# Half-head norms from TensorE sums, and scores ahead of the scatter in the first half slot

### Which function is being tuned?

```python
q = (hidden_states @ Wq.T + bq).reshape(b, s, H, QD)          # H = 8, QD = 64
mu = jnp.mean(q, axis=-1, keepdims=True)
var = jnp.mean((q - mu) ** 2, axis=-1, keepdims=True)
q = (q - mu) / jnp.sqrt(var + 1e-05) * ln_g + ln_b
q0, q1 = (q[..., :HALF], q[..., HALF:])                       # HALF = 32
s0 = jnp.einsum('bshq,eq->bshe', _l2norm(q0), _l2norm(keys0)) # 64 keys each
s1 = jnp.einsum('bshq,eq->bshe', _l2norm(q1), _l2norm(keys1))
sc0, ix0 = jax.lax.top_k(s0, K)                               # K = 16
...
```

### What was edited?

With r the power of the head's variance, the sum of squares of a half head of `q_1` is written as r^2 A + 2 r B + C. A is the sum of the squared centred query times the squared gain, made by TensorE with four more columns in `half_c`; B comes from TensorE as `x2T` times `wgb`, plus a bias row; C is a constant of the bias. VectorE takes both sums out of PSUM in one operation (40 columns instead of 8), GpSimd puts the terms together in four operations, VectorE takes the maximum with 1e-24. ScalarE's second square and VectorE's reduction of it are gone. Two loads of `ln_g` as a column and the constants are made in the set-up. In the first half slot TensorE's `scores` stand ahead of `scatter`, and ScalarE's `score_units` ahead of `scattered`.

```diff
@@ GpSimd
+            head_sums = q_ss[:, 0:24].rearrange("p (c x) -> p c x", x=6)
+
+            def half_norms(t0):
+                rs = q_rs[:, :].unsqueeze(2).broadcast_to([P, H, 2])
+                gp.wait_ge(F["rq"], t0 + 1)
+                G.tensor_tensor(q_un[:, :, :].rearrange("p (c j) s -> p c j s", j=2),
+                                head_sums[:, :, 2:6].rearrange("p c (j s) -> p c j s", s=2),
+                                q_rs[:, :].rearrange("p (c j) -> p c j", j=2).unsqueeze(3).broadcast_to([P, 4, 2, 2]),
+                                ALU.mult).then_inc(F["un1"], 1)
+                gp.wait_ge(F["un1"], t0 + 1)
+                G.tensor_tensor(q_un[:, :, :], q_un[:, :, :], q_ss[:, 24:24 + HS].rearrange("p (h s) -> p h s", s=2),
+                                ALU.add).then_inc(F["un2"], 1)
+                gp.wait_ge(F["un2"], t0 + 1)
+                G.tensor_tensor(q_un[:, :, :], q_un[:, :, :], rs, ALU.mult).then_inc(F["un3"], 1)
+                gp.wait_ge(F["un3"], t0 + 1)
+                G.tensor_tensor(q_un[:, :, :], q_un[:, :, :], b_norm[:, :, :], ALU.add).then_inc(F["un4"], 1)
...
             def unit_halves(t0):
-                gp.wait_ge(F["ss2"], t0 + 1)
+                gp.wait_ge(F["un"], t0 + 1)
...
                 if q_on:
                     deviation(t0)
-                if q_on:
+                    half_norms(t0)
                     shifted(t0)
@@ VectorE
             def query_squares(t0, bank=pM):
                 dv.wait_ge(F["ssp"], t0 + 1)
-                V.tensor_scalar(q_ss[:, :], bank[:, 384:384 + H], EPS, None, ALU.add).then_inc(F["ss"], 1)
-
-            def half_squares(t0):
-                dv.wait_ge(F["sq2"], t0 + 1)
-                V.tensor_reduce(q_t2[:, :], q_sq2[:, :, :], AX, ALU.add).then_inc(F["t3"], 1)
-                dv.wait_ge(F["t3"], t0 + 1)
-                V.tensor_scalar(q_ss2[:, :], q_t2[:, :], 1e-24, None, ALU.max).then_inc(F["ss2"], 1)
+                dv.wait_ge(F["un4"], t0)
+                V.tensor_tensor(q_ss[:, :], bank[:, 384:384 + 24 + HS], sums_c[:, :], ALU.add).then_inc(F["ss"], 1)
+
+            def half_norms(t0):
+                dv.wait_ge(F["un4"], t0 + 1)
+                V.tensor_scalar(q_ss2[:, :], q_un[:, :, :].rearrange("p h s -> p (h s)"), 1e-24, None,
+                                ALU.max).then_inc(F["un"], 1)
@@ VectorE, set-up
+            V.tensor_tensor(b_two[:, :], b_sb[:, :], b_sb[:, :], ALU.add)
+            V.tensor_tensor(b_sq[:, :], b_sb[:, :], b_sb[:, :], ALU.mult)
+            dv.wait_ge(other_loads, 16 * len(OTHER_LOADS))
+            for n in range(4):
+                V.tensor_tensor(half_c[32 * n:32 * n + 32, 2 + n:3 + n], g_col[32 * n:32 * n + 32, :],
+                                g_col[32 * n:32 * n + 32, :], ALU.mult).then_inc(setup_g, 1)
+            dv.wait_ge(setup_g, 4)
+            V.tensor_tensor(q_1[0:1, :, :], bqg, b_two[0:1, :].unsqueeze(1).broadcast_to([1, H, DH]), ALU.mult)
+            V.tensor_tensor(q_r[:, :, :], wqg[:, :, :], b_two[:, :].unsqueeze(1).broadcast_to([D, H, DH]),
+                            ALU.mult).then_inc(setup_g, 1)
             att_norms(1)
             att_token(1)
+            dv.wait_ge(setup_g, 5)
+            V.tensor_reduce(rows[:, BGB:ROWS], q_1[0:1, :, :].rearrange("p h (s d) -> p (h s) d", d=HALF), AX,
+                            ALU.add).then_inc(setup_t, 1)
+            V.tensor_reduce(b_half[:, :], b_sq[:, :].rearrange("p (s d) -> p s d", d=HALF), AX, ALU.add)
+            V.tensor_reduce(wgb[:, :], q_r[:, :, :].rearrange("p h (s d) -> p (h s) d", d=HALF), AX,
+                            ALU.add).then_inc(setup_g, 1)
+            dv.wait_ge(setup_g, 6)
+            V.tensor_copy(b_norm[:, :, :], b_half[:, :].unsqueeze(1).broadcast_to([P, H, 2]))
+            split(15, BGB, ROWS)
             query_squares(0)
@@ TensorE
-            def query_sums(t0, bank=pM):
+            def query_sums(k, t0, bank=pM):
+                pe.wait_ge(row_parts, 3)
+                pe.wait_ge(F["ss"], t0)
+                T.matmul(bank[:, 408:408 + HS], x2T[k][:, :], wgb[:, :], start=True, stop=False)
+                row_bias(bank[:, 408:408 + HS], BGB, HS)
                 pe.wait_ge(F["sq"], t0 + 1)
-                pe.wait_ge(F["ss"], t0)
                 for c in range(4):
-                    last = T.matmul(bank[:, 384 + 2 * c:386 + 2 * c], q_sq[:, c, :], half_c[:, :], start=True, stop=True)
+                    last = T.matmul(bank[:, 384 + 6 * c:390 + 6 * c], q_sq[:, c, :], half_c[:, :], start=True, stop=True)
...
-                if sc_on and q_on and k == 0:
-                    scatter(ts)
                 if late_on:
                     if q_on:
                         pe.wait_ge(F["qr"], t0 + 1)
                     scores(t1)
+                if sc_on and q_on and k == 0:
+                    scatter(ts)
@@ ScalarE
-            def half_squares(t0):
-                ac.wait_ge(F["q1"], t0 + 1)
-                C.activation(q_sq2[:, :, :].rearrange("p l d -> p (l d)"),
-                             q_1[:, :, :].rearrange("p h d -> p (h d)"), ACT.Square).then_inc(F["sq2"], 1)
...
-                if q_on:
-                    half_squares(t0)
-                if sc_on and q_on and k == 0:
-                    scattered(ts)
                 if sc_on and q_on and k == 1:
                     low_rows(ts)
...
                 if late_on:
                     score_units(kk, t1)
+                if sc_on and q_on and k == 0:
+                    scattered(ts)
```

More of the change, by code:

```diff
@@ L52, in tower_program @@
     BQG, BLG, BOUT = 0, INNER, INNER + HM
-    ROWS = BOUT + D
+    BGB = BOUT + D
+    ROWS = BGB + HS
     ctx = ExitStack()
@@ L72, in tower_program @@
         bqcT = sb("bqcT", [P, 4])
-        half_c = sb("half_c", [P, 2])
+        half_c = sb("half_c", [P, 6])
+        g_col = sb("g_col", [P, 1])
+        b_two = sb("b_two", [P, DH])
+        b_sq = sb("b_sq", [P, DH])
+        b_half = sb("b_half", [P, 2])
+        b_norm = sb("b_norm", [P, H, 2])
+        wgb = sb("wgb", [D, HS])
+        sums_c = sb("sums_c", [P, 24 + HS])
         rest = sb("rest", [1, 2, ROWS])
@@ L157, in tower_program @@
         q_sq = sb("q_sq", [P, 4, P])
-        q_ss = sb("q_ss", [P, H])
+        q_ss = sb("q_ss", [P, 24 + HS])
+        q_un = sb("q_un", [P, H, 2])
+        q_ss2 = sb("q_ss2", [P, HS])
         q_rs = sb("q_rs", [P, H])
@@ L161, in tower_program @@
         q_1 = sb("q_1", [P, H, DH])
-        q_sq2 = sb("q_sq2", [P, HS, HALF])
-        q_ss2 = sb("q_ss2", [P, HS])
-        q_t2 = sb("q_t2", [P, HS])
         q_rn = sb("q_rn", [P, HS])
@@ L209, in tower_program @@
         ids_in = sem("ids_in"); gathered0 = sem("gathered0"); gathered1 = sem("gathered1"); gathered = sem("gathered"); gathered2 = sem("gathered2")
-        logit_weight = sem("logit_weight"); row_parts = sem("row_parts")
+        logit_weight = sem("logit_weight"); row_parts = sem("row_parts"); setup_g = sem("setup_g")
         pc = sem("pc"); setup_v = sem("setup_v"); setup_p = sem("setup_p"); setup_t = sem("setup_t")
@@ L218, in tower_program @@
             "st", "mv", "t", "rs", "x2", "x2Tp", "x2T", "qc", "q", "inner", "ssp", "sq", "gate", "ss", "t2", "rq", "qr", "q1",
-            "sq2", "ss2", "t3", "rn", "qn", "qnTp", "qnT", "sc", "y")}
+            "un1", "un2", "un3", "un4", "un", "rn", "qn", "qnTp", "qnT", "sc", "y")}
         S = {n: sem("s_" + n + "_done") for n in (
@@ L230, in tower_program @@
             (wx_sb[:, :, :], wx.rearrange("(h d) i -> d h i", d=DH)), (wsT_sb[:, :], wsT), (bxT_sb[:, :], bxT),
-            (bsl_sb[:, :], bslice), (temp_sb[:, :], temperature.partition_broadcast(P)), (rows[:, BOUT:ROWS], bout)]
+            (bsl_sb[:, :], bslice), (temp_sb[:, :], temperature.partition_broadcast(P)), (rows[:, BOUT:BGB], bout)]
         QUERY_LOADS = [
@@ L239, in tower_program @@
             (bfx_sb[:, 1, :], bfx.rearrange("p (h d) -> (p h) d", d=DH)),
-            (downT_sb[:, :], downT), (up_sb[:, :], up[0:E, :])]
+            (downT_sb[:, :], downT), (up_sb[:, :], up[0:E, :]),
+            (g_col[0:DH, :], ln_g.rearrange("o d -> d o")), (g_col[DH:P, :], ln_g.rearrange("o d -> d o"))]
         FIRST, LAST = -1, BATCHES + 2
@@ L369, in att_deviation @@
                 G.tensor_tensor(a_rs[:, tiles], a_rs[:, tiles], mhalf_c[:, tiles], ALU.pow).then_inc(A["rs"], 1)
+            head_sums = q_ss[:, 0:24].rearrange("p (c x) -> p c x", x=6)
[13 more added lines that the diff above has]
+                G.tensor_tensor(q_un[:, :, :], q_un[:, :, :], b_norm[:, :, :], ALU.add).then_inc(F["un4"], 1)
             def deviation(t0):
                 gp.wait_ge(F["ss"], t0 + 1)
-                G.tensor_tensor(q_rs[:, :], q_ss[:, :], mhalf_c[:, 0:H], ALU.pow).then_inc(F["rq"], 1)
+                G.tensor_tensor(q_rs[:, :].rearrange("p (c j) -> p c j", j=2), head_sums[:, :, 0:2],
+                                mhalf_c[:, 0:H].rearrange("p (c j) -> p c j", j=2), ALU.pow).then_inc(F["rq"], 1)
```

(31 more changed lines are left out.)

### What did one profiled run look like?

How to read it: one execution, slowest core, us unless ns; L and a number is a source line. 1 busy time by engine, 2 the same in 40 slices (tenths; PEclk the granted TensorE clock), 3 DMA queues, 4 the chain that set the end, 5 groups by cost and what they waited for, 6 DMA issues and landing times.

```text
span 418.3 us, 8369 instructions
## 1 busy us (share of the span) xinstructions
PE 284.7 (68%) x2678; PEld 213.4 (51%) x2683; DVE 327.9 (78%) x1452; ACT 180.9 (43%) x392; POOL 281.9 (67%) x316
## 2 busy tenths in 40 slices
PE   0978787885676877688767877887787664632451
PEld 0655554554455655566555655665566543522340
DVE  2783339367889989998999899989998889999830
ACT  1031335243344555455545554655455445442430
POOL 4575277395838784989498859885978688764410
PEclk9999998686899968966998598759896866665566
DMA  5201000000000001100110011001100110100111
GB/s 115 64 25 27 0 2 2 1 1 2 0 2 13 2 2 19 21 2 1 19 19 0 0 19 19 0 0 19 19 0 0 21 19 2 19 6 15 21 20 25
DMA packets 25361, 5.88 MB, mean 14 GB/s; under 512 B 19444, under 2 KB 24821, under 8 KB 25334
## 3 DMA queue, kind: packets, MB, share of 16 engines
q1 hardware_dynamic: 23988, 4.10, 5.6%
q0 software_dynamic: 512, 1.05, 1.0%
q10 hardware_dynamic: 834, 0.40, 0.4%
HBM read 3.44 MB, written 2.10 MB: 13 GB/s over the span
## 4 chain that ended last, share of the span: by engine, by line
DVE 26%; POOL 25%; PE 22%; issue 12%; ACT 11%; DMA 2%; POOLq 0%; DVEq 0%
POOL q_rs L373 6%; POOL keym L407 5%; ACT ohl L1247 5%; DVE best L643 4%; POOL q L377 4%; PE pT L1052 4%; POOL q_rn L394 3%; PE pB L1032 3%; DVE key L713 2%; DVE ohlb L767 2%; POOL cand L359 2%; ACT y L1327 2%; DVE ohw L759 2%; PE pQ L1065 2%; DMA h_all<-tok_dram,ids_sb 2%
## 5 line engine op out<-in xcount | busy, mean ns | idle before, releaser
L1052 PE MATMUL pT<-ohl,ohw 128*32 128x64 f32 x1024 | 49.6, 373 | 36.9 <-ACT ohl L1247 36.9
L1052 PEld LDWEIGHTS pT<-ohl,ohw 128*32 128x32 f32 x1024 | 44.5, 178 | 41.9 <-issue 28.2
L407 POOL TENSOR_TENSOR keym<-key,keylt 128x1024 f32<-128x1024 f32 x16 | 37.6, 2352 | 34.8 <-DVE keylt L652 34.8
L394 POOL TENSOR_TENSOR q_rn<-q_ss,mhalf_c 128x16 f32<-128x16 f32 x16 | 46.9, 2930 | 5.6 <-DVE q_ss L703 5.6
L1247 ACT ACTIVATE ohl<-ohlb 128x1024 f32<-128x1024 bf16 x32 | 31.9, 1045 | 33.3 <-DVE ohlb L767 33.3
L373 POOL TENSOR_TENSOR q_rs<-q_ss,mhalf_c 128x8 f32<-128x8 f32 x16 | 33.1, 2067 | 10.6 <-DVE q_ss L697 10.6
L377 POOL TENSOR_TENSOR q<-q_r,b_sb 128x512 f32<-128x512 f32 x16 | 23.1, 1444 | 24.1 <-DVE q_r L708 24.1
L1094 PE MATMUL pS<-kb,q_nT 64*128 64x128 f32 x256 | 26.0, 361 | 13.5 <-DVE q_r L708 12.8
L648 DVE MAX8 best<-keym 128x8 f32<-128x64 f32 x256 | 35.1, 209 | 0.0
L643 DVE MAX8 best<-key 128x8 f32<-128x64 f32 x256 | 33.9, 209 | 0.5 <-issue 0.5
L359 POOL TENSOR_TENSOR cand<-rel 128x128 int32<-128x128 int32 (+4 forms) x80 | 32.3, 439 | 1.3
(11 more groups left out here) (205 smaller groups left out, 779.6 us busy)
## 6 DMA issues: line engine op xcount, KB each, us to landing
scratch<-sct SPq DMA_DIRECT2D x64, 16.0 KB, 1.9
wacc<-scratch SPq DMA_DIRECT2D x16, 64.0 KB, 1.8
out_dram<-res SPq DMA_DIRECT2D x16, 64.0 KB, 1.6
wqT_sb<-ffn_wqT_dram ACTq DMA_DIRECT2D x1, 256.0 KB
wx_sb<-wx_dram SPq DMA_DIRECT2D x1, 256.0 KB
h_all<-tok_dram,ids_sb POOLq DMA_INDIRECT x16, 2.6
wout_sb<-woutT_dram SPq DMA_DIRECT2D x1, 256.0 KB
wfxT_sb<-wfxT_dram SPq DMA_DIRECT2D x1, 256.0 KB
```

The source lines that it names most:

```text
L394: G.tensor_tensor(q_rn[:, :], q_ss2[:, :], mhalf_c[:, :], ALU.pow).then_inc(F["rn"], 1)
L407: G.tensor_tensor(keym[:, :, :], key[:, :, :], keylt[:, :, :], ALU.mult).then_inc(S["mask"], 1)
L1052: last = T.matmul(pT[32 * j:32 * j + 32, c * GRP * LO:(c + 1) * GRP * LO], ohw[:, :, first:P:P // GRP], ohl[:, :, first:P:P // GRP].rearra ...
```

### How long did it take before?

| | us |
|---|---|
| median of 3 runs | 418.9 (416.73 to 420.31) |
| the profiled execution, its own time | 420.17 |
| its span in the profile | 418.3 |
| VectorE busy | 327.9 (78%) |
| TensorE matmul busy | 284.7 (68%) |
| GpSimd busy | 281.9 (67%) |
| ScalarE busy | 180.9 (43%) |

### What was predicted before the run?

VectorE and GpSimd were taken to wait for each other in turn, a VectorE saving counting only where GpSimd does not end last. Loop some -1 us and set-up +1 us gave 419 us, range 412 to 426.

### What happened to the run time?

New time over old: 1.0161, so slower.

| | before | with the change |
|---|---|---|
| median, us | 418.9 (416.73 to 420.31) | 426.56 (423.38 to 429.74) |
| ratio to before | | 1.0161 [1.0092, 1.023] |
| the profiled execution, its own time | 420.17 | 423.46 |
| its span | 418.3 | 421.7 |
| VectorE busy | 327.9 | 325.9 |

What follows compares the result with a forecast made beforehand.

Steps and rivals of the forecast that it cites:

- the set-up's term: Set-up: about 3 us of new VectorE work, about 2 us given back by two tiles' shorter chain, +1 us net.
- The wait: Set-up, VectorE: three 512-wide passes of 0.67 us each and a split, about 3 us ahead of the first sums.
- The shorter chain behind the sums: Set-up: the shorter chain of two tiles was to give back about 2 us.
- The loop: Steady pairs of tiles: net about -0.15 us a pair, some -1 us in seven pairs.
- the window of 37 us: Loop: taken as a steady pair of tiles, with VectorE busy 35.13 us and GpSimd 27.68 us.
- four GpSimd operations: Behind the power: about 1.1 us added for each tile, eating the 0.81 us wait in the second half slot.
- The candidates: Second half slot: they move back about 0.4 us and VectorE waits for them instead of reducing, about +0.2 us.
- TensorE's two small products: In front of the sums: about 0.35 us added, making the row maximum in the first half slot wait that much longer.
- The later scatter: First half slot: the 3.08 us scatter, pushed behind the scores, pushes the attention slices too.
- 0.35 us of the gain: First half slot: of the 0.7 us of VectorE time saved there, 0.35 us was kept as gain.
- The rival I had named: GpSimd operations and later scatter paid in full, 0.7 us a pair, set-up gives nothing back: 427 us; slower by over 1%: 0.27.

### Why was the prediction wrong about the set-up?

I had forecast no change, 419 us, with the loop some 1 us shorter and the set-up 1 us longer. The kernel came out 1.6% slower by the ratio, 425.6 us on the 418.9 of the kernel before, just inside the range of 412 to 426; its own median of 426.56 us lies just above. That the range reached so far was no merit of the sum. The step that failed is the set-up's term: put at +1 us, it measured +6.5 us.

**The main cause** is the place of the new constants. VectorE makes them between the first query and its sums. With the same operations moved ahead of the first attention's row maximum, and nothing else changed, the ratio falls from 1.0161 [1.0092, 1.023] to 1.0010 [0.9957, 1.0063]: about 1.5%, or 6 us, of a kernel of 419. With the old order of scores and scatter the same move takes the ratio from 1.0082 [1.0047, 1.0116] to 0.9975 [0.9934, 1.0017], about 1.1%. That the place costs is shown twice beyond the intervals; its size is not sharper than these two numbers.

**The set-up, term by term.** ScalarE's copy of the transposed tile starts a tile's query; its start is called the tile's start here, and the third tile is the first of the loop's half slots. From the first tile's start to the third's there are 25.46 us before and 31.98 with the change, 6.5 us more.

- The wait: I had said about 3 us of VectorE work ahead of the first sums. Measured, the sums are read 2.8 us later, 7.31 us after the tile's start against 4.52. The size is right, in part by luck. I had counted three passes of 512 columns and a split; the change has four such passes and small operations besides, 4.4 us of VectorE's time. TensorE waited 1.9 us of it, and the rest of the 2.8 is mostly its own: 0.4 us for the two new products and 0.5 us because the products of the sums took 1.48 us instead of 1.00.
- The shorter chain behind the sums: I had said that it gives 2 us back. With the constants made early the distance from the first tile to the third is 24.10 us, so it is 1.4 us at most (that kernel also had the clock at 1.00 from 60 to 68 us where the kernel before had about 0.8).
- What was missing: the remaining 5.1 us (6.5 - 2.8 + 1.4), the larger part of the cost, all of it behind the first sums. TensorE stood idle from 50.84 to 52.73 us, waiting for the constants; its granted clock then went from 1.00 to 0.50 and stayed at 0.50 from 56 to 64 us, the stretch in which the second query and the attention are a chain of TensorE work: the eight pieces of the second query's product took 2.08 us, in the kernel before 1.16. With products that only fill the wait, and nothing else changed, the distance from the first sums to the third tile went from 24.67 to 21.09 us: 3.6 of the 5.1 us are the clock. The other 1.5 us are not taken apart; the clock was low there for 3.4 us even with the filling products. The Trainium skill, "TensorE: Matmul & The Clock Gate", What's actually happening, says that a hardware block sets TensorE's clock by how busy it has been lately, at 1.2 or 2.4 GHz. The trace agrees: 0.50 of 2.4 GHz for 13.6 us after the idle time, and for 3.4 us when the idle time is filled.

I had costed a wait on VectorE by its own length, and had not asked what TensorE would do in it and after it.

**The loop** I had put at -0.15 us a pair, some -1 us in all. In the traces it is neutral as far as they can tell: from the sixth tile to the last 206.30 us before, 205.87 and 206.96 in two traces with the change. A slip of mine does not touch the sum: the window of 37 us that I called a pass is a part of one; by the tiles a pass takes 41.9 us (198.44 to 240.34), with VectorE busy 38.50.

- Second half slot: four GpSimd operations, forecast at 1.1 us, took 1.11. The candidates were to end 0.4 us later; against the start of their tile they end 0.2 us later (14.58 us against 14.37). VectorE, rid of a reduction of 0.67 us, waits 0.78 us for them, and goes on at the same point as before: 14.61 us after the tile's start against 14.63. The forecast was a loss of 0.2 us; it was nothing. The saving turned into a wait there, as forecast.
- First half slot: TensorE's two small products were to cost 0.35 us. The sums are read 0.25 us later after the tile's start (4.06 us against 3.81), but the row maximum starts only 0.05 us later (5.97 against 5.92). The later scatter pushes the attention slices, as I had said, and VectorE waits 0.26 us for them; between 135 and 345 us this wait is in all five traces with the new order and in none of the three with the old. I had kept 0.35 us of the gain; by the end of the slot none of it is left (the next tile is 3.50 us late, this one 3.26).

**The slower side.** The rival I had named, 427 us, hit the time and not the reason. It let the loop pay 0.7 us a pair, and the loop paid nothing that can be seen; it let the set-up pay 3 us, and the set-up paid 6.5.

**What stays open.** The two traced executions differ by 3.3 us only, the medians by 7.7. In the traced pair the third tile is 7.05 us late but the sixth only 3.26: the kernel before has its own stretch at the lower clock, 0.58 and 0.56 in the windows from 72 to 80 us, in which the change has 1.00. A second trace of the change gives back as much (6.28 us late at the third tile, 2.09 at the sixth). Two of the four first executions of the change took 429.7 us and have no trace; that they missed this give-back is a guess. What lets the clock fall is not settled either: in the kernel before TensorE stood idle 1.57 us at 44.87 us and kept 1.00, and with the filling products the clock fell at 58.4 us behind an idle stretch of 0.56 us. Nor is it settled what the order of scores and scatter costs: with the old order put back alone the ratio was 1.0082 [1.0047, 1.0116], half the slowdown, but its interval overlaps that of the change, and its set-up was as slow.

### What carries over to other kernels?

Constants that a change needs can cost by where they are made more than by how long they take: here 4.4 us of VectorE work cost some 5 to 6 us between a product and its sums, and nothing that could be measured some 15 us earlier, where the engine stood idle. Before a wait is costed by its length, look at what TensorE does in it: if it goes idle there, the next products may run at half the clock, as they did here behind 1.9 us, and filling products in the wait are a cheap test of that. In a loop where two engines wait for each other in turn, work that is taken from one and given to the other can come back as a wait, as 0.67 us of reduction came back as 0.78 us here; follow each half slot to the operation that ends last in it.

### What did the runs show of the hardware?

With the constants made early, two of VectorE's small copies took more than eight times as long as in the change, beside GpSimd's making of a table (timeline of that kernel):

```profile
35.42 0.66 DVE L905 TENSOR_REDUCE wgb<-q_r 128x16 f32<-128x512 f32 x1
...
35.64 1.94 POOL L479 IOTA lo_iota<- 128x2048 bf16 x1
36.11 1.49 DVE L908 COPY b_norm<-b_half 128x16 f32<-128x16 f32 x1
36.20 1.42 DVE L555 CAST parts<-rows 1x16 bf16<-1x16 f32 x1
```

In the change the same copies took 0.18 and 0.15 us. Both end at 37.60 to 37.62, when GpSimd's operation ends at 37.58; the kernel with the old order besides shows the same (1.49 and 1.41 us). The reduction ahead of them, which ran beside the start of the table, took 0.66 us, as in the change. The Trainium skill, "SBUF — State Buffer", SBUF: two separate sides, says that VectorE, in some of its operations, and GpSimd share a pair of ports that one of them holds for a whole instruction while the other is blocked. The trace agrees: the copies ended with the other engine's operation, whatever their own length. It cost the kernel nothing that shows: the row maximum of the slice attention (`a_mx`) that follows starts at 40.37 us, in the change at 40.34.
